# Rotary turn of an attention kernel: the addition moved from GpSimd to VectorE, with the masked keys filled in there

**Profile.** One profiled execution on the slowest core, in us unless ns is written; L12 is line 12 of the kernel. 1 busy time (PEld: TensorE's weight loads), 2 busy tenths in 40 slices (PEclk: granted clock), 3 DMA queues, 4 the chain that ended last, 5 costly groups with the idle time before them and its releaser, 6 DMA issues. The chain is left out here.

```text
span 1263.8 us, 33135 instructions
## 1 busy us (share of the span) xinstructions
PE 1099.1 (87%) x13006; PEld 716.7 (57%) x13006; DVE 957.2 (76%) x1761; ACT 730.9 (58%) x1297; POOL 693.5 (55%) x498
## 2 busy tenths in 40 slices
PE   1446999999999999999999999999968873999996
PEld 0322556656656656655665665566648762666663
DVE  5825889889989988988998998989944664555553
ACT  3522666666666666666666666666644551555553
POOL 1072784586488378558648737853349435323232
PEclk9875999999999999999999999999998886999999
DMA  8033232423333243242332324316536423333331
GB/s 268 1 75 94 62 91 59 114 71 94 89 85 96 58 118 82 63 107 73 92 92 82 85 68 118 87 41 177 206 114 233 148 79 101 51 54 51 55 53 16
DMA packets 103968, 117.03 MB, mean 93 GB/s; under 512 B 47293, under 2 KB 86014, under 8 KB 102526
## 3 DMA queue, kind: packets, MB, share of 16 engines
q1 hardware_dynamic: 91406, 100.46, 28.7%
q0 software_dynamic: 7152, 8.43, 3.9%
q10 hardware_dynamic: 5248, 5.92, 1.6%
HBM read 39.46 MB, written 36.87 MB: 60 GB/s over the span
## 5 line engine op out<-in xcount | busy, mean ns | idle before, releaser
L764 ACT ACTIVATE prob<-sc,key_bias 128x512 f32<-128x512 f32 x640 | 405.2, 684 | 148.5 <-PE sc L627 145.0
L837 DVE TENSOR_REDUCE part_max<-mx 128x1 f32<-128x427 f32 x768 | 419.9, 593 | 81.7 <-PE mx L639 81.4
L929 POOL TENSOR_TENSOR prob_lo<-prob 128x1024 bf16<-128x1024 f32 x128 | 249.2, 1947 | 237.7 <-ACT prob L764 237.7
L849 DVE TENSOR_TENSOR prob_lo<-prob 128x1024 bf16<-128x1024 f32 x192 | 282.7, 1472 | 10.3 <-ACT prob L764 6.6
L666 PE MATMUL pv<-VV,prob 128*128 128x65 bf16 x2560 | 269.3, 193 | 21.9 <-POOL prob_lo L929 21.7
L666 PEld LDWEIGHTS pv<-VV,prob 128*128 128x128 bf16 x2560 | 240.4, 99 | 61.6 <-POOL prob_lo L929 29.1
L668 PE MATMUL pv<-VV,prob_lo 128*128 128x65 bf16 x2560 | 270.6, 196 | 0.0
L667 PE MATMUL pv<-VV,prob 128*128 128x64 bf16 x2560 | 269.4, 193 | 0.0
L667 PEld LDWEIGHTS pv<-VV,prob 128*128 128x128 bf16 x2560 | 238.1, 98 | 25.9 <-issue 0.2
L639 PE MATMUL mx<-K,Q 128*128 128x427 bf16 x768 | 239.3, 353 | 10.7 <-DMA K<-we 6.2
L626 PE MATMUL sc<-Q,K 128*128 128x512 bf16 x640 | 246.5, 385 | 0.6 <-ACT prob L764 0.6
(11 more groups left out here) (181 smaller groups left out, 1465.1 us busy)
## 6 DMA issues: line engine op xcount, KB each, us to landing
expert_inputs<-zeros SPq DMA_DIRECT2D x129, 129.0 KB, 2.6
Q<-we SPq DMA_DIRECT2D x48, 256.0 KB, 4.0
we<-in_w_exp SPq DMA_DIRECT2D x8, 1536.0 KB, 7.9
q32s<-q SPq DMA_DIRECT2D x128, 64.0 KB, 2.0
attention_out<-o_out SPq DMA_DIRECT2D x64, 128.0 KB, 1.9
o_in<-attention_out SPq DMA_DIRECT2D x16, 512.0 KB, 4.0
K<-we SPq DMA_DIRECT2D x48, 160.0 KB, 3.8
VV<-next_v SPq DMA_DIRECT2D x16, 322.5 KB, 3.8
```

What stands on the lines that cost most here:

```text
L764: act.activation(prob[:, s % PRING, j, :], sc[n % 2][:], ACT.Exp, bias=key_bias[:, t:t + 1], scale=HD ** -0.5).then_inc(exp_done, 1)
L837: dve.tensor_reduce(part_max[:, b_ % 2, qt, h:h + 1], mx[:, pl.part_banks(qt, h)[0]:pl.part_banks(qt, h)[-1] + 1, 0:pl.width], mybir.AxisL ...
L849: dve.tensor_tensor(prob_lo[:, s % PRING, 0:g, :], prob[:, s % PRING, 0:g, :], hi_half(prob[:, s % PRING, 0:g, :])[:, :, 1::2], ALU.subtra ...
L929: pool.tensor_tensor(prob_lo[:, s % PRING, 0:g, :], prob[:, s % PRING, 0:g, :], hi_half(prob[:, s % PRING, 0:g, :])[:, :, 1::2], ALU.subtr ...
```

**Timings so far.**

- time, median of 3 runs: 1265.67 us (1265.6 to 1270.54)
- profiled execution: its own time / its span: 1265.67 / 1263.8 us
- PE busy: 1099.1 us (87%)
- PEld busy: 716.7 us (57%)
- DVE busy: 957.2 us (76%)
- ACT busy: 730.9 us (58%)
- POOL busy: 693.5 us (55%)
- granted TensorE clock, mean: 0.948
- `prob_lo` on POOL, L929: x128, mean 1947 ns
- `prob_lo` on DVE, L849: x192, mean 1472 ns
- `part_max` on DVE, L837: x768, mean 593 ns
- DVE pass over `ropek` with `invalid`, L467: x1, 1887 ns

**Computes.**

```python
def _layer_norm(x, g, b, eps=1e-05): ...
def _rope(x, theta=10000.0):            # pairs of channels turned by position * frequency
    ...
    return x * cos + rot * sin
q = (layer_norm(x) @ Wq + bq); k = (layer_norm(ctx) @ Wk + bk); v = (layer_norm(ctx) @ Wv + bv)   # 16 heads of 64
q = _rope(q)
k = _rope(k)
scores = einsum('bhqd,bhkd->bhqk', q, k) * (1.0 / sqrt(64))
scores = where(arange(1601) < _lenS2, scores, -inf)
attn = softmax(scores, axis=-1)
x = x + (einsum('bhqk,bhkd->bhqd', attn, v) merged over heads) @ Wo + bo
x = x + top-2-of-8 expert FFN(layernorm(x))        # not touched
```

**Modification.** Before, masked keys were made equal to key 0 ahead of the projection (in `b_valid` and in the cosine table) and a column `key_bias` of -1000 was added in the exponential. After, `b_valid` and both rope tables are zero at masked keys, and after the rotation DVE adds the already turned key 0 (`key0`, one column) at them; the exponential has no bias column. The addition `by_cos + by_sin` of a Q unit goes from POOL to DVE. For a K unit POOL still makes the sum (`turned_raw`), and DVE then adds `invalid * key0` to it. DVE does its `turn` in the slot behind the hook in which POOL makes the sines, after the cosines of the next unit.

```diff
--- before.py
+++ after.py
@@ -29,7 +29,6 @@
 L = 1601
 E, FF = 8, 512
 EPS = 1e-5
-MASKED = -1000.0
 DT = D // P
 KT = -(-L // P)
 LP = KT * P
@@ -220,7 +219,6 @@
             sb, _ = maker(upto_attend)
             XH, XL, CHI, CLO, ropeq, ropek, invalid = (early[k] for k in ("XH", "XL", "CHI", "CLO", "ropeq", "ropek", "invalid"))
             validc = sb("validc", [P, KT])
-            key_bias = sb("key_bias", [P, KT])
 
             w32, w_hi, w_lo = (early[k].rearrange("p (k d) n -> p k d n", d=DT) for k in ("w32", "w_hi", "w_lo"))
             bqk = sb("bqk", [P, 2])
@@ -241,8 +239,8 @@
     rows_before = cst[:, P + KT + E:2 * P + KT + E]
     w32, w_hi, w_lo, bqk, w_loaded, w_hi_made, w_lo_made = (have[k] for k in (
         "w32", "w_hi", "w_lo", "bqk", "w_loaded", "w_hi_made", "w_lo_made"))
-    XH, XL, CHI, CLO, ropeq, ropek, invalid, validc, key_bias, ident_b, eps_col, ident = (have[k] for k in (
-        "XH", "XL", "CHI", "CLO", "ropeq", "ropek", "invalid", "validc", "key_bias", "ident_b", "eps_col", "ident"))
+    XH, XL, CHI, CLO, ropeq, ropek, invalid, validc, ident_b, eps_col, ident = (have[k] for k in (
+        "XH", "XL", "CHI", "CLO", "ropeq", "ropek", "invalid", "validc", "ident_b", "eps_col", "ident"))
     NT = KT + ST
     with ExitStack() as ctx:
         sb, pb = maker(ctx)
@@ -265,8 +263,6 @@
         std = sb("std", [P, NG, GN])
         rstd = sb("rstd", [P, NG, GN])
         shift = sb("shift", [P, C_GROUPS, GN])
-        key0 = sb("key0", [P, DT])
-        from_key0 = sb("from_key0", [P, DT])
         NB = 4
         NS = 4
         T32 = sb("T32", [P, NS, 512])
@@ -283,8 +279,6 @@
         rope_loaded = sem("rope_loaded")
         wo_loaded, bias_ready, bias_made = sem("wo_loaded"), sem("bias_ready"), sem("bias_made")
         b_valid_made, valid_cols = sem("b_valid_made"), sem("valid_cols")
-        key0_made, from_key0_made, invalid_made = sem("key0_made"), sem("from_key0_made"), sem("invalid_made")
-        cos_valid = sem("cos_valid")
         tail_clear = sem("tail_clear")
         consts_made = sem("consts_made")
         stats_made = sem("stats_made")
@@ -360,11 +354,8 @@
                 root(1)
                 act.wait_ge(gb_loaded, 32)
                 act.wait_ge(valid_made, 1)
-                act.wait_ge(from_key0_made, 1)
                 for d in range(DT):
-                    act.activation(b_valid[:, d, :], valid[:], ACT.Identity, scale=from_key0[:, d:d + 1],
-                                   bias=key0[:, d:d + 1]).then_inc(b_valid_made, 1)
-                act.activation(invalid[:], valid[:], ACT.Copy, scale=-1.0, bias=1.0).then_inc(invalid_made, 1)
+                    act.activation(b_valid[:, d, :], valid[:], ACT.Copy, scale=gb[:, 1, d:d + 1]).then_inc(b_valid_made, 1)
                 for n in range(C_TURNS):
                     high(n)
                 scale(C_TURNS)
@@ -372,6 +363,7 @@
                     scale(n)
                     high(n - 1)
                 high(len(turns) - 1)
+                act.activation(invalid[:], valid[:], ACT.Copy, scale=-1.0, bias=1.0)
 
             @block.vector
             def _(dve):
@@ -443,13 +435,6 @@
                 dve.tensor_scalar(valid[:], keyb[:], len_f[:, 0:1], None, ALU.is_lt).then_inc(valid_made, 1)
                 dve.wait_ge(x_loaded, 16)
                 moments_of(1)
-                dve.wait_ge(gb_loaded, 32)
-                dve.wait_ge(turned, DT)
-                for d in range(DT):
-                    dve.tensor_scalar(key0[:, d:d + 1], tp[d][:, 0, 0:1], gb[:, 0, d:d + 1], gb[:, 1, d:d + 1],
-                                      ALU.mult, ALU.add).then_inc(key0_made, 1)
-                dve.wait_ge(key0_made, DT)
-                dve.tensor_tensor(from_key0[:], gb[:, 1, :], key0[:], ALU.subtract).then_inc(from_key0_made, 1)
                 reciprocals(1)
                 normalise(1)
                 dve.wait_ge(b_valid_made, DT)
@@ -461,10 +446,7 @@
                 dve.wait_ge(valid_made, 1)
                 dve.wait_ge(rope_loaded, 16)
                 for c in range(2):
-                    dve.tensor_tensor(ropek[:, c, :], ropeq[:, c, 0:LP], valid[:], ALU.mult).then_inc(cos_valid, 1)
-                dve.wait_ge(invalid_made, 1)
-                dve.wait_ge(cos_valid, 1)
-                dve.tensor_tensor(ropek[:, 0, :], ropek[:, 0, :], invalid[:], ALU.add)
+                    dve.tensor_tensor(ropek[:, c, :], ropeq[:, c, 0:LP], valid[:], ALU.mult)
                 for n in range(C_TURNS, len(turns)):
                     low(n)
                 dve.wait_ge(wo_loaded, 48)
@@ -489,8 +471,6 @@
                 pool.wait_ge(small_loaded, 32)
                 pool.tensor_copy(before_b[:], rows_before)
                 pool.tensor_scalar(region[:], rank8, -float(S), float(E * S), ALU.mult, ALU.add)
-                pool.wait_ge(valid_cols, 1)
-                pool.tensor_scalar(key_bias[:], validc[:], -MASKED, MASKED, ALU.mult, ALU.add)
 
             @block.tensor
             def _(pe):
@@ -514,8 +494,8 @@
 
 
 def attend(nc, sem, maker, have):
-    XH, XL, CHI, CLO, ropeq, ropek, validc, key_bias, ident_b = (have[k] for k in (
-        "XH", "XL", "CHI", "CLO", "ropeq", "ropek", "validc", "key_bias", "ident_b"))
+    XH, XL, CHI, CLO, ropeq, ropek, invalid, validc, ident_b = (have[k] for k in (
+        "XH", "XL", "CHI", "CLO", "ropeq", "ropek", "invalid", "validc", "ident_b"))
     w_pairs, b_pairs, o_dram = (have[k] for k in ("w_pairs", "b_pairs", "o_dram"))
     w32, w_hi, w_lo, bqk, w_loaded, w_hi_made, w_lo_made = (have[k] for k in (
         "w32", "w_hi", "w_lo", "bqk", "w_loaded", "w_hi_made", "w_lo_made"))
@@ -539,7 +519,9 @@
         q32s = sb("q32s", [P, 4, QC])
         by_cos = sb("by_cos", [P, 2, QC])
         by_sin = sb("by_sin", [P, QC])
+        turned_raw = sb("turned_raw", [P, QC])
         turned = sb("turned", [P, 2, QC])
+        key0 = sb("key0", [P, 1])
         prob = sb("prob", [P, PRING, 2, QC])
         prob_lo = sb("prob_lo", [P, PRING, 2, QC], BF16)
         part_max = sb("part_max", [P, 2, QT, 3])
@@ -556,8 +538,8 @@
         pj_ready = sem("pj_ready")
         pj_read_act = sem("pj_read_act")
         swapped = [sem(f"swapped{i}") for i in range(4)]
-        cos_done, sin_done = sem("cos_done"), sem("sin_done")
-        turn_done = sem("turn_done")
+        cos_done, sin_done, sum_made, turn_done = sem("cos_done"), sem("sin_done"), sem("sum_made"), sem("turn_done")
+        key0_made = sem("key0_made")
         qk_hi_made, qk_lo_made = sem("qk_hi_made"), sem("qk_lo_made")
         v_hi_made, v_lo_made = sem("v_hi_made"), sem("v_lo_made")
         q_loaded = [sem("q_loaded0"), sem("q_loaded1")]
@@ -761,7 +743,7 @@
                         need(act, pv_done, p, BLOCKS * pl.groups, s + 1)
                         for j, (n, t) in enumerate(pl.tiles_of(s)):
                             need(act, scores_ready, p, BLOCKS * pl.kt, n + 1)
-                            act.activation(prob[:, s % PRING, j, :], sc[n % 2][:], ACT.Exp, bias=key_bias[:, t:t + 1], scale=HD ** -0.5).then_inc(exp_done, 1)
+                            act.activation(prob[:, s % PRING, j, :], sc[n % 2][:], ACT.Exp, scale=HD ** -0.5).then_inc(exp_done, 1)
 
                     def copy_out(p, i):
 
@@ -823,6 +805,28 @@
                         dve.scalar_tensor_tensor(out=by_cos[:, u % 2, 0:n], in0=pj[:, 0:n], scalar=bqk[:, kind:kind + 1],
                                                  in1=(ropeq, ropek)[kind][:, 0, cols], op0=ALU.add, op1=ALU.mult).then_inc(cos_done, 1)
 
+                    def first_key(pair, least=0):
+
+                        need(dve, cos_done, pair, QK_UNITS, 4 + 1, least)
+                        need(dve, sin_done, pair, QK_UNITS, 4 + 1, least)
+                        need(dve, turn_done, pair, QK_UNITS, 4, least)
+                        dve.tensor_tensor(key0[:], by_cos[:, 0, 0:1], by_sin[:, 0:1], ALU.add).then_inc(key0_made, 1)
+
+                    def turn(pair, u, least=0):
+
+                        kind, cols, n = pl.unit_block(u)
+                        if kind == 0:
+                            need(dve, cos_done, pair, QK_UNITS, u + 1, least)
+                            need(dve, sin_done, pair, QK_UNITS, u + 1, least)
+                            need(dve, qk_lo_made, pair, QK_UNITS, u - 1, least)
+                            dve.tensor_tensor(turned[:, u % 2, 0:n], by_cos[:, u % 2, 0:n], by_sin[:, 0:n], ALU.add).then_inc(turn_done, 1)
+                            return
+                        need(dve, sum_made, pair, 4, u - 4 + 1, least)
+                        need(dve, key0_made, pair, 1, 1, least)
+                        need(dve, qk_lo_made, pair, QK_UNITS, u - 1, least)
+                        dve.scalar_tensor_tensor(out=turned[:, u % 2, 0:n], in0=invalid[:, cols], scalar=key0[:, 0:1],
+                                                 in1=turned_raw[:, 0:n], op0=ALU.mult, op1=ALU.add).then_inc(turn_done, 1)
+
```

(22 more changed lines are left out.)

**Effect.** The changed kernel takes 1280.61 us (median of 4 runs, 1278.47 to 1282.29) against 1267.68 us (1265.6 to 1270.54) for the kernel before: ratio 1.01, 95% interval [1.0069, 1.013]. It is slower by about 13 us.

A forecast was written before the change was run, and what follows sets the result against it. The prediction took PE to bound the attention slots, busy 13.40 of 13.50 us in a block with two projections. Its terms, -21 + 7 - 4 = -18 us, gave about 1248 us, range 1233 to 1267.

The forecast's parts named there:

- POOL's hook work makes PE wait in the Q block: Attention block turning Q units 2 and 3: moving Q sums off POOL removes most of the stall, 21 us over 7 pairs.
- DVE gains some 5 us a pair: Attention slots: DVE gains four additions of about 0.75 us and four of about 0.54 us a pair.
- Most of it hides in 1 to 2 us of free DVE time a block: Attention slots: most added DVE work hides; delayed row maxima in Q and K blocks cost 1 us a pair, 7 us.
- -21 and +7: Attention slots, 7 pairs: 21 us gained from the removed PE stall, 7 us charged for DVE work that shows.
- The stretch ahead of the slots and the preparation give back about 4 us: Before the slots: faster Q sums of pair 0 give about 2.5 us; prepare loses a DVE pass of 1.89 us.
- The strongest way to the other side: Attention slots: DVE waits for POOL, most of 35 us shows, POOL still stalls PE; about 1282 us; slower overall: 0.12.

**Why the prediction was wrong.**

The main cause: the added DVE operations have both inputs in SBUF and are held up while POOL works, and they were put into blocks in which DVE had little room. With operations of the same shapes, but one input in PSUM (and done ahead of the next unit's cosines instead of behind them), the kernel took 1256.43 us instead of 1280.61. With that order kept and only the Q sums given two SBUF inputs again, it took 1277.59. Of the parts, the filling of masked keys (K fill: one sum of one column, the first-key operation, and four fills in each pair) is the loss: with the K units left on POOL and only the Q sums moved, the kernel took 1245.34 us, less than the 1266.47 us of the kernel before.

- *POOL's hook work makes PE wait in the Q block, and taking the Q sums off it removes that stall and the clock dip, 3 us a pair.* Right. Five of the seven such blocks went from about 17.6 to 14.4 us and two from 15.9, 19.3 us together where 21 were forecast. The granted clock in the block shown went from 0.90 to 1.00, and PE's wait for POOL in the stage from 21.7 to 0.6 us. With the Q sums moved alone against all sums on POOL, the kernel took 1245.34 for 1259.2 us.
- *DVE gains some 5 us a pair, priced by its cosine passes.* This is the step that failed. A cosine pass reads PSUM and one SBUF tensor; the new operations read two SBUF tensors. In one pair the four Q sums took 5.3 us (1329 ns each), the four fills 4.2 us (1047 ns), and the first-key operation, which the sum did not count at all, 1.7 us: 11.2 us instead of 5. With an input in PSUM they measured 667, 536 and 141 ns; the first two are close to the 0.75 and 0.54 us that had been assumed. The view, DVE and the changed kernel, 240 to 347 us:

```profile
L822 DVE TENSOR_TENSOR turned<-by_cos,by_sin 128x512 f32<-128x512 f32 x4 | 5.3, 1329 | 0.0
L827 DVE SCALAR_TENSOR_TENSOR turned<-we,key,turned_raw 128x320 f32<-128x320 bf16 x4 | 4.2, 1047 | 0.1
...
L813 DVE TENSOR_TENSOR key<-by_cos,by_sin 128x1 f32<-128x1 f32 x1 | 1.7, 1728 | 0.0
```

- *Most of it hides in 1 to 2 us of free DVE time a block, 1 us a pair shows.* Wrong by the same term. Before, the third block of a pair held 11.83 us of DVE work in 12.80 us, about 1 us of room (start:end us, length, busy us of PE, PEld, DVE, ACT and POOL, granted clock, DMA share, GB/s):

```profile
272.60:285.40 12.80, 12.80 (x171) 8.11 (x170) 11.83 (x19) 9.22 (x16) 10.12 (x9) 1.00 0.26 75
```

  It received a Q sum (1.55), the first-key operation (1.73) and a fill (0.55), and grew to 16.4 us with DVE busy for 16.27. For the 7 pairs, -21 and +7 were to be -14 us. The stage measured -19.3 us in the second blocks and +36.1 us in the first, third, fourth and fifth, with -2.0 us elsewhere: +14.8 us. PE's waits say the same: 21.1 us less for POOL's `prob_lo`, 34.0 us more for DVE's row maxima.
- *The stretch ahead of the slots and the preparation give back about 4 us, 2.5 by faster Q sums and 1.9 by a DVE pass that is gone.* The second part is seen: the first cosine pass begins at 61.99 us instead of 63.86. The first part is not: from the first to the last cosine pass of pair 0 it took 24.4 us instead of 24.1, and in three further kernels with the same code up to there 26.9 to 28.0 us. The first exponential of the slots begins 1.6 us earlier than before (116.5 for 118.0 us), but in those three kernels it begins 2.2 to 3.6 us later than in the changed one, so one profile doesn't settle the size of this term. With every sum on POOL, all that is left of the change was worth 7.3 us (1259.2 for 1266.47).
- *The strongest way to the other side: DVE, in order, waits in its slot for POOL's sines or sum, most of the added 35 us shows while POOL still stalls PE, and the time is about 1282 us.* The time came out there (1280.61), but not by that path, so the agreement is luck. DVE did become what PE waits for. But POOL no longer held PE up (0.6 us), and DVE did not wait on POOL's semaphores in the slots: its operations took twice their time, the smallest ten times, beside POOL's. The rows before the change had the warning in them. DVE's `prob_lo`, two SBUF inputs, took from 1.21 to 2.79 us for one shape, while the 512-column cosine passes in the slots took 0.74 to 0.75:

```profile
L849 DVE TENSOR_TENSOR prob_lo<-prob x192: 1206/1227/2791, 119.3 to 936.9; 128x1024 bf16<-128x1024 f32 x192
```

The K fill had no gain to set against its cost. POOL still makes the sum for K units, so nothing left POOL; the fill and the first-key operation were added on top. They cost 31.8 us with the Q sums on POOL (1290.96 for 1259.2) and 35.3 us with them on DVE (1280.61 for 1245.34).

What stays open: how the 24 us between two SBUF inputs and one in PSUM (1280.61 and 1256.43) divide between Q and K. With only the K operations in PSUM the kernel took 1277.59 us. But there the Q sums stood ahead of the cosine passes and took 1.65 us each, and PE waited 20.4 us for the cosine passes to free its PSUM bank, which it did not do in the changed kernel. A kernel with the K operations alone in PSUM and the Q sums in their old place was not tried.

**What to carry to other kernels.**

Before work goes from POOL to DVE, price it by DVE rows with the same kinds of inputs and with POOL busy beside them, not by rows of the same shape that read PSUM; here that was 1.36 us against 0.67. Read the room of the receiving engine block by block, and separate what a change moves from what it adds: the Q sums left POOL and gained 13.9 us, the K fill left nothing behind and cost 35.3 us. If such an operation must be on DVE, one input still in PSUM made its time short and steady here. Look then at what frees that bank: with held-up sums ahead of it, PE waited 20.4 us for the bank.

**What the runs showed of the hardware.**

- A DVE operation with two SBUF inputs that began while a POOL operation ran ended shortly behind that operation, whatever its own size. In the slots of the changed kernel the lag was 0.55 us for 512 columns (28 of 28), 0.34 to 0.35 for 320 (21), 0.01 to 0.02 for one column (7), and 1.08 to 1.17 for the 1024 columns of DVE's `prob_lo` (93). So the sum of one column, 0.16 us when alone, took 1.73 us. DVE operations with an input in PSUM kept their time beside POOL: cosine passes of 512 columns took 0.72 to 0.75 us.
- Which one began first decided. DVE's `prob_lo` kept 1.21 to 1.23 us in the 27 cases in which it began ahead of a POOL operation, and then POOL was held up: `by_sin` of 128x512 took 1.26 us with no such DVE operation beside it (kernel before) and 2.30 us at 265.87 us of the changed kernel, where DVE's `prob_lo` had begun 0.04 us earlier and lasted for 1.21 us.
- Taking one held-up operation away hands the wait on: without the first-key operation, the fill behind it took 2.05 us instead of 0.55. What an operation costs there depends on when it meets POOL's; the Q sum in front of the cosines instead of behind them had a median of 1.65 us instead of 1.36.
- An exponential of 128x512 took 684 ns with a bias column and 595 ns without. As ACT was not the bound, it waited for scores longer instead (182.9 us for 145.0).
